# Writes of turned blocks issued from ScalarE's queue instead of SyncE's

**Profile.** One profiled execution on the slowest core, in us unless ns is written; L12 is line 12 of the kernel. 1 busy time (PEld: TensorE's weight loads), 2 busy tenths in 40 slices (PEclk: granted clock), 3 DMA queues, 4 the chain that ended last, 5 costly groups with the idle time before them and its releaser, 6 DMA issues.

```text
span 732.0 us, 15551 instructions
## 1 busy us (share of the span) xinstructions
PE 671.0 (92%) x6272; PEld 492.9 (67%) x6272; DVE 592.6 (81%) x608; ACT 221.0 (30%) x484; POOL 490.2 (67%) x516
## 2 busy tenths in 40 slices
PE   5676789889999999989999999989999999999998
PEld 4444556567766777767776677657776677677775
DVE  6698988778888888878888788878887788867884
ACT  5556543122412323123411304222331224111101
POOL 5777777777777777677767777577757777674000
PEclk9698999999999999999999999999999999999999
DMA  7443252553536433562436343363336534352210
GB/s 202 106 101 94 64 159 71 157 152 86 141 94 169 124 84 102 157 165 76 135 91 180 101 114 102 112 179 101 87 99 170 138 97 132 95 155 68 73 44 1
DMA packets 78055, 83.79 MB, mean 114 GB/s; under 512 B 16648, under 2 KB 62480, under 8 KB 77984
## 3 DMA queue, kind: packets, MB, share of 16 engines
q1 hardware_dynamic: 59200, 66.87, 29.6%
q0 software_dynamic: 16384, 8.42, 8.4%
q10 hardware_dynamic: 2400, 7.51, 3.8%
HBM read 64.31 MB, written 18.42 MB: 113 GB/s over the span
## 4 chain that ended last, share of the span: by engine, by line
PE 51%; DMA 17%; DVE 13%; issue 8%; SPq 8%; ACT 2%; ACTq 0%; DVEq 0%
PE t_ps L468 18%; PE z_ps L482 16%; DMA s_rows<-HL 13%; DVE prod L769 8%; PE mlp_ps L504 7%; SPq L322 7%; PE hot_ps L431 4%; DMA S<-s_rows 3%; DVE W L733 2%; PE mlp_ps L451 2%; DVE picked L755 2%; PE turn_ps L414 1%; DVE HL L738 1%; PE mlp_ps L519 1%; PE hot_ps L519 1%
## 5 line engine op out<-in xcount | busy, mean ns | idle before, releaser
L391 POOL DMA_INDIRECT E<-in_tbl,idx x512 | 490.0, 957 | 179.9 <-issue 153.1
L769 DVE TENSOR_TENSOR prod<-t_ps,X 128x1024 f32<-128x1024 f32 (+1 forms) x440 | 507.3, 1173 | 117.0 <-PE t_ps L468 99.5
L468 PE MATMUL t_ps<-S,W 128*128 128x256 f32 x1680 | 288.0, 302 | 33.9 <-DVE prod L769 16.6
L468 PEld LDWEIGHTS t_ps<-S,W 128*128 128x128 f32 x1680 | 226.5, 191 | 96.8 <-DVE prod L769 53.0
L482 PE MATMUL z_ps<-prod,picks 128*32 128x256 f32 x3360 | 217.7, 386 | 0.2 <-ACT z L654 0.2
L482 PEld LDWEIGHTS z_ps<-prod,picks 128*32 128x32 f32 x3360 | 102.7, 110 | 71.5 <-issue 2.2
L504 PE MATMUL mlp_ps<-z,stage 128*128 128x256 f32 x392 | 96.7, 384 | 0.0
L654 ACT ACTIVATE z<-z_ps 128x256 f32<-128x256 f32 x48 | 18.5, 385 | 196.4 <-PE z_ps L482 196.4
L504 PEld LDWEIGHTS mlp_ps<-z,stage 128*128 128x128 f32 x392 | 70.9, 193 | 7.4
L624 ACT ACTIVATE X<-turn_ps 128x256 f32<-128x256 f32 x80 | 30.6, 383 | 119.8 <-PE turn_ps L417 110.0
L647 ACT ACTIVATE apart<-qp,cols 128x256 f16<-128x256 f16 x112 | 50.7, 503 | 2.4
(11 more groups left out here) (48 smaller groups left out, 204.2 us busy)
## 6 DMA issues: line engine op xcount, KB each, us to landing
S<-s_rows SPq DMA_DIRECT2D x280, 128.0 KB
s_rows<-HL SPq DMA_DIRECT2D x70, 256.0 KB
E<-in_tbl,idx POOLq DMA_INDIRECT x512
qp<-qp_rows SPq DMA_DIRECT2D x28, 256.0 KB
stage<-in_m ACTq DMA_DIRECT2D x26, 240.0 KB, 3.6
stage<-in_w SPq DMA_DIRECT2D x1, 1792.0 KB
z<-in_hot ACTq DMA_DIRECT2D x2, 512.0 KB, 5.1
dense<-in_dense SPq DMA_DIRECT2D x8, 128.0 KB
```

What stands on the lines that cost most here:

```text
L391: pool.indirect_dma_start(out=E[:, e % E_RING, bt, s * EMB:(s + 1) * EMB], out_offset=None, in_=tables[f], in_offset=bass.IndirectOffsetOn ...
L468: last = pe.matmul(t_ps[:, (g + par) % 2, a, :], W[:, end - P:end], S[:, slot, a, :], start=True, stop=True)
L769: nc.vector.tensor_tensor(prod[:, g % PROD_RING, 0:size, :], t_ps[:, (g + par) % 2, 0:size, :], X[:, x_slot(m, par), :].unsqueeze(1).broad ...
```

**Old kernel.**

| what | value |
|---|---|
| median of 3 runs | 738.05 us (737.98 to 738.53) |
| the profiled execution's own time | 733.82 us |
| its span | 732.0 us |
| TensorE matmul busy | 671.0 us (92%) |
| VectorE busy | 592.6 us (81%) |
| GpSimd busy | 490.2 us (67%) |
| ScalarE busy | 221.0 us (30%) |
| granted TensorE clock, mean | 0.981 of full speed |
| writes of HL to `s_rows` on SyncE's queue | 70, of 256 KB |
| reads of `s_rows` into S on SyncE's queue | 280, of 128 KB |

**Task.**

```python
e = jnp.stack([tbl_0[ids[:, 0]], ..., tbl_39[ids[:, 39]]], axis=1)    # 2048 x 40 x 32
iidx, jidx = jnp.triu_indices(40, k=1)
z = jnp.einsum('bpd,pde,bpe->bp', e[:, iidx, :], bilinear_matrices, e[:, jidx, :])
h = jnp.concatenate([z, dense_ctx], axis=1)                           # 2048 x 796
h = jnp.maximum(h @ W_top1 + b_top1, 0.0)                             # 512 wide
h = jnp.maximum(h @ W_top2 + b_top2, 0.0)                             # 256 wide
y = h @ W_top3
```

**Change tried.** SyncE no longer issues the write of HL; it only waits for it to land and issues the reads. ScalarE issues the write, at the step after the one in which it copied the turned block, behind that step's copy of z and ahead of a turned copy of that step. A turn at step 54 is sent at step 0 of the next chunk.

```diff
--- before.py
+++ after.py
@@ -117,6 +117,13 @@
 def turns_at(step, first, last):
     own = [(0, n) for n, at in (FIRST_TURN_STEP if first else TURN_STEP).items() if at == step]
     return own + [(1, n) for n, at in NEXT_TURN_STEP.items() if at == step and not last]
+
+
+def rows_sent_at(step, first):
+
+    if step == 0:
+        return [] if first else [(0, n) for n, at in NEXT_TURN_STEP.items() if at + 1 == NG]
+    return [(ahead, n) for ahead, n in turns_at(step - 1, first, False) if ahead or not first]
 
 
 
@@ -306,9 +313,6 @@
 
             def load_s(c, n):
                 slot, ring = S_SLOT[n], n % HL_RING
-                sp.wait_ge(tails, turn_of(c, n) + 1)
-                sp.dma_start(t_rows[n].rearrange("a d h b -> (a d) (h b)"),
-                             HL[:, ring, :, :].rearrange("p h b -> p (h b)").bitcast(F32)).then_inc(rows_out[ring], FULL)
                 sp.wait_ge(rows_out[ring], (turn_of(c - 1, n) // HL_RING + 1) * FULL)
                 if S_RANK[n]:
                     users = [(c, m) for m in range(n) if S_SLOT[m] == slot]
@@ -629,6 +633,12 @@
                     act.wait_ge(rows_out[ring], ((c - 1) * BLOCKS + n) // HL_RING * FULL)
                 nc.scalar.activation(HL[:, ring, 0, :], turn_ps[:, 0:CHUNK], ACT.Copy).then_inc(turn_free, 1)
 
+            def send_rows(c, n):
+                ring = n % HL_RING
+                act.wait_ge(tails, turn_of(c, n) + 1)
+                act.dma_start(t_rows[n].rearrange("a d h b -> (a d) (h b)"),
+                              HL[:, ring, :, :].rearrange("p h b -> p (h b)").bitcast(F32)).then_inc(rows_out[ring], FULL)
+
             def keep_spread(n, part):
                 bank, slot = z_ps if n < HOT else mlp_ps, FIRST_S_SLOT[n]
                 users = [m for m in range(n) if FIRST_S_SLOT[m] == slot]
@@ -684,6 +694,9 @@
                     for Z in range(ZT - 1):
                         if keep_step(Z) == step:
                             keep_z(c, par, Z)
+                    for ahead, n in rows_sent_at(step, first):
+                        if not (last and ahead):
+                            send_rows(c + ahead, n)
                     for ahead, n in turns_at(step, first, last):
                         keep_turned(c + ahead, n, (par + ahead) % 2)
                     if first and step in SPREAD_AFTER:
```

**Outcome.** New time over old: 0.9834, so faster.

The changed kernel takes 724.39 us (median of 4 runs, 724.27 to 725.71) against 738.01 us: ratio 0.9834, 95% interval 0.9801 to 0.9867. The gain is thus 9 to 14 us. Ratios and intervals here are those recorded with the runs; the plain quotients of the medians, 0.9815 and 0.9873, differ from them a little.

A forecast was written before the change was run, and what follows sets the result against it. TensorE, busy 92% of the span, was taken to bound the kernel. Of its 13.7 us of waits for S, 11 were expected to go: 738.0 - 11 = 727 us, range 723 to 735.

The forecast's parts named there:

- The sum: TensorE's waits for reads of S: 13.7 us in all, of which 11 us should go, none moved elsewhere.
- Where the waits were: TensorE's 11 waits for S, 13.7 us, placed at about one in each of seven chunk borders.
- Block 4: At one chunk border, block 4's write goes out near 389.3; its reads follow at 391.8 instead of 394.09, 2.3 us sooner.
- Block 5: At that border, block 5's write leaves 1.4 to 2.4 us sooner, reads about 2 us earlier, covering TensorE's 1.65 us idle.
- Beside the reads rather than behind them.: Block 5's write on ScalarE's queue runs beside the reads; even at its old 5.05 us it lands by about 400.5.
- The 0.34 us for each issue: ScalarE takes on 63 to 67 write issues at SyncE's 0.34 us, about 23 us, on an engine busy 221 of 732.
- The rival: ScalarE's tail waits and issues delay its copies, 0.5 us per each of 67 writes, half exposed: 745 us; slower 0.08.
- Its slack: GpSimd still has 20.9 us of waits for turned tiles to give up, so TensorE's waits should not move there.

**Why the prediction was right.**

The kernel writes each block of four fields' rows (256 KB) to DRAM and reads it back spread over the lanes, and TensorE transforms what comes back. The main cause of the gain is the order in which these writes could leave. SyncE issued a block's write only when its program came to it, behind the reads of the block before (which wait for that block's own write to land) and behind other loads; TensorE, which sets the pace, then waited 13.7 us for the rows. With the writes issued by ScalarE a step after the turn, these waits are 3.5 us in the profile and 2.2 us in a second one, and the time fell from 738.0 to 724.4 us. Two runs settle that it is the order. With ScalarE's queue used but each write held until SyncE had reached its old place, the kernel took 735.6 us against 733.1 us for the kernel before on the same chip, with 10.1 us of waits. With all writes on SyncE's queue and only block 5's write moved ahead of the two id reads and the dense read, it took 725.5 us against 733.1 us, where the whole change took 723.8 us.

Point by point:

- **The sum.** It took the 13.7 us of TensorE's waits for the rows as all that could be won and expected 11 us of it. Measured were 13.6 us in one set of runs and 9.3 us in the other; the profile's waits fell by 10.2 us. The forecast of 727 us was 2.6 us above the measured time, inside 723 to 735 us. The 13.7 us were read from an execution of 733.8 us and taken from a median of 738.0 us; how much the slower executions waited was not seen. That 13.6 us were won where the waits of the profiles fell by 10.2 us is thus not accounted for by this sum, and the closeness of the number is in part luck.
- **Where the waits were.** The forecast put about one at each of seven chunk borders. They were six before block 5's first transform (8.9 us) and five before those of blocks 2 and 3 (4.8 us). It argued from block 5 alone, and it was luck that the change acts on both: with only block 5's write moved to ScalarE the kernel took 730.6 us, with all but those of blocks 4 and 5 also 730.6 us, against 736.2 us.
- **Block 4.** Times are counted from VectorE's addition into z early in the chunk. Block 4's write was forecast just ahead of it (0.06 us) and left 0.11 us behind it. The write then took 3.3 us to land, so the reads went 1.3 us sooner in the chunk, not 2.3 us: that term was too large.
- **Block 5.** The write was forecast 1.4 to 2.4 us sooner and left 1.5 us sooner (6.54 instead of 8.03 us behind that addition). It could not leave much sooner: the forecast went by ScalarE's copy, but VectorE's tail of the block ended 6.5 us behind that addition before and now. It took 5.17 us to land, as before (5.06 us), so the reads went 1.4 us sooner, not 2. By itself this does not cover the wait of 1.65 us. The rest came from the reads, whose rows TensorE used 5.0 us after their issue before and about 4.6 us after it now, which the forecast had not counted on.
- **"Beside the reads rather than behind them."** The forecast hoped for nothing from this, and there was nothing: issued after the reads of the next ids, block 5's write took 4.6 to 5.2 us on SyncE's queue and 4.0 to 5.6 us on ScalarE's, and the second queue with the writes held at their old places took 735.6 us against 733.1 us. The Trainium skill's page "DMA: Bandwidth & Descriptors", section "Issuing engines are not separate DMA queues", says that DMAs from any engine run on the same 16 engines and interleave, and that issuing from several saves only the sequencer's time. The 5.17 us on the second queue against 5.06 us on the first agree with it. The 1.2 to 1.7% won here does not speak against it, but "the sequencer's time" has to be read to include the time in which the issuing program waits for something else.
- **ScalarE.** The 0.34 us for each issue was right (0.33 us; there are 70 issues, not 63 to 67, so 23 us as forecast), and so was that its waits cost nothing: it waits 23.3 us for tails, and TensorE's largest group of waits for ScalarE is 1.9 us (2.0 us before). The rival, 745 us by ScalarE holding up the others, did not come. Its own terms don't give 745 us either: half of 67 times 0.5 us is 17 us, which makes 755 us.
- **GpSimd.** Its slack was used as expected: its waits for turned tiles fell from 20.9 to 10.8 us as the chunks grew shorter. Freeing buffers sooner for all blocks was not needed for the gain: moving block 5's write alone, in SyncE's program, has most of it.

**What to carry to other kernels.**

An engine that issues DMAs is a program in order, and a write that is ready can stand behind another transfer's semaphore wait; look in the queue's timeline for the time between "data ready" and "issued" before thinking of bandwidth (here VectorE's tail, the last part of block 5, ended at 395.88 us and the write left at 397.39 us). Where a store feeds a load that the bounding engine waits for, issue the store from the engine that knows first that the data is ready, or move it up in the one program: here one moved line brought 1.0% and the whole move 1.2%, run side by side; the two are not clearly apart. When one such wait is found, list them all: those of other blocks may hang on the same program, and lateness is handed down from one block to the next.

**What was not expected of the hardware.**

How long block 5's 256 KB write took went with what had been issued just ahead of it, whichever queue that was on. Taken from its issue to the issue of the reads that wait for it, over all chunks that read ids (256 KB each) at this place, in all eight profiles: issued behind the two id reads, or during the second one's issue, it took 4.0 to 5.6 us (32 writes, median 5.0; 4.6 to 5.2 us on SyncE's queue, 4.0 to 5.6 us on ScalarE's). Issued ahead of them it took 2.8 to 4.2 us (16 writes, median 3.2; 2.8 to 4.2 us on SyncE's queue, 3.0 to 3.8 us on ScalarE's). Thus the moved line got block 5's reads out 10.74 us behind the z add in the chunk compared above, sooner than the second queue did (11.71 us). With only block 5's write on ScalarE's queue, the one chunk in which TensorE still waited for block 5 is one in which the write was issued just after the first id read: it took 5.4 us. No run varies the id reads alone, so that they cause the difference is likely, not shown.
